# Second attention: keys rounded once, their copy in memory with gaps of zeros that two heads read from two offsets

## Chip, core and metric

One core of a Trainium2 chip runs the whole program. The metric is device time of one execution in microseconds. Before the change three runs took 1791.23, 1793.85 and 1794.28 us, median 1793.85.

## What is computed

Two layers of attention and a mixture of experts follow one another on x of 128 sequences, 64 positions and 128 features. The change touches the second attention alone:

```python
q = proj(query, Wq, bq)      # (128, 16 heads, 64, 8)
k = proj(key, Wk, bk)
v = proj(value, Wv, bv)
A = jnp.einsum('bhtd,bhsd->bhts', q, k)
Brel = jnp.einsum('bhtd,tsd->bhts', q, pos_k)
scores = (A + Brel) / math.sqrt(DK)
m = mask[:, None, :, :] == 0
scores = jnp.where(m, neg, scores)
attn = jax.nn.softmax(scores, axis=-1)
attn = jnp.where(m, 0.0, attn)
x = jnp.einsum('bhts,bhsd->bhtd', attn, v) + jnp.einsum('bhts,tsd->bhtd', attn, pos_v)
```

The query is the normalised x, key and value are projections of `ctx_1024`.

## The kernel before

The program runs in four stages, one after another: first attention with routing, experts, second attention (`phase_c`), last mixture. `phase_c` works in 16 slots of 512 tokens (`NS` slots, `W` tokens, which are `BPS` = 8 sequences of 64). A slot has 8 groups of 4 sequences by 16 query positions (`QB`, `QT`, `GROUPS`).

Scores come out of bf16 matmuls although q and k are f32. Each operand is cut into three bf16 parts whose sum is the f32 value, and six products of parts (`TERMS`) lie along the contraction: 6 terms by 16 features of a pair of heads are 96 partitions (`KT`). For that, the parts of the keys, which lie with 128 features on partitions, must come to lie with the features of one pair of heads on the 16 partitions of each term, the 8 pairs side by side (`k_ops`). This goes by way of memory: SP stores the parts to a scratch tensor and loads them back once for each term (`spread`, L1164 to L1177).

One matmul of L1535 makes the scores of both heads of a pair: its stationary operand has 16 features by 128 columns, 64 keys for the first head and 64 for the second. The first head's columns must be zero in the second head's 8 features, and the other way around. Before the change the zeros are made in arithmetic: ACT writes the keys twice (`keys`, L1250 to L1254), with a scale that is 1 or 0 for each feature (`head_f`) and a bias with the same zeros (`bk_h`), so `k_f` has 1024 columns. All that follows works on 1024 columns: DVE's cast to the first part (`first_part`, L1386), the subtraction of it (`rest`, L1146), DVE's cast to the second part (`second_part`, L1393), the third part as a difference (`third_part`, L1152). In slot 0 DVE does all four, in later slots POOL does the subtractions. The queries take the same steps on 512 columns.

SP does a slot's transfers in one fixed order: load context and mask, then for keys and after them for queries: wait for the first part, store it, wait for the store, three loads (the terms that use part 0); wait for the third part, store parts 1 and 2 in one DMA, wait, three loads. The transfers for slot s + 1 run during slot s. PE starts a slot at L1528, behind the waits for `k_loaded`, `q_loaded` and the mask.

PE's own order in a slot is written out by hand in `body`: the keys of the next slot are projected in group 1, values times probabilities and the position values (L1604) of the slot before in group 2, the queries of the next slot in group 3. So the keys' chain starts early in a slot, the queries' in its middle.

Constants are made once in `AttentionConstants.prepare`, by POOL, beside the experts' matmuls. It also cuts the position keys into parts and loads them by 12 DMAs of 8 partitions each (L1068). In the last stage, SP stores the gates from 8 partitions (L1801).

Of the kernel before, what the change touches and what calls it, by code (L numbers as in the profile page):

```python
# [21 lines left out]
W = TPS * P  # L22
# [956 lines left out]
BPS = W // S  # L979
HP = H // 2  # L980
DP = 2 * HD
QB, QT = 4, 16
GROUPS = (BPS // QB) * (S // QT)
LAG = 2
MASKED, FLOOR = -1e30, -1e29
TERMS = ((0, 0), (0, 1), (0, 2), (1, 0), (1, 1), (2, 0))
# [6 lines left out]
class AttentionConstants:  # L993


    def __init__(self, nc, ctx):
        sb = lambda n, s, d=F32: ctx.enter_context(nc.sbuf_tensor("k_" + n, s, d))
        self.w_f = sb("w_f", [P, 4, D])
        self.w_h, self.w_l = sb("w_h", [P, 2, D], F32R), sb("w_l", [P, 2, D], F32R)
        self.bq, self.bk, self.bk_h = sb("bq", [P, 1]), sb("bk", [P, 1]), sb("bk_h", [P, 2])  # L1000
        self.head_f = sb("head_f", [P, 2])
        self.eye2 = sb("eye2", [P, 2, S], BF16)
        self.eye = sb("eye", [P, P], BF16)
        self.pick = sb("pick", [P, QB, P], BF16)
        self.posk = sb("posk", [KT, S, 2, S], BF16)
        self.posv = sb("posv", [P, (2 * S + 1) * DP])

        self.v = sb("v", [P, BPS, HP, VW])
        self.mask = sb("mask", [P, 2, BPS // 2, S, 2], BF16)
        self.max_t = sb("max_t", [P, 2, P], BF16)  # L1010
        self.tiny = sb("tiny", [P, 1])

    def prepare(self, nc, g, ctx, pool):

        PC = S * S * HD // P
        sb = lambda n, s, d=F32: ctx.enter_context(nc.sbuf_tensor("kp_" + n, s, d))
        sem = lambda n: ctx.enter_context(nc.semaphore("k_" + n))
        pos_f, pos_r, pos_p = sb("pos_f", [P, PC]), sb("pos_r", [P, PC]), sb("pos_p", [P, 3, PC], BF16)
        pick_f = sb("pick_f", [P, QB, P])
        scratch = nc.dram_tensor("k_pos_parts", [3, HD, S * S], BF16).ap()  # L1020
        loaded, zeroed, picked, split, stored, spread, made = map(sem, (
            "loaded", "zeroed", "picked", "split", "stored", "spread", "made"))

# [7 lines left out]
        pool.memset(self.max_t[:].rearrange("p a s -> p (a s)"), 0.0).then_inc(zeroed, 1)  # L1031
        pool.memset(self.tiny[:], 1e-30).then_inc(zeroed, 1)
        pool.memset(pick_f[:], 0.0).then_inc(picked, 1)
        pool.wait_ge(zeroed, 5)
        pool.wait_ge(picked, 1)
        for h in range(2):
            for i in range(2):
                at = (2 + i) * DP + h * HD
                pool.memset(self.v[h * S:(h + 1) * S, :, i::2, at:at + HD], 1.0).then_inc(zeroed, 1)
        pool.wait_ge(zeroed, 9)  # L1040
        for i in range(2):
            rows = pick_f[:].rearrange("p c (h s) -> p c h s", h=2)
            pool.affine_select(out=rows, in_=rows, compare_op=ALU.not_equal, fill=(1.0, -1.0)[i], base=-2 * QB * i,
# [4 lines left out]
        pool.tensor_copy(self.eye[:], g.ident[:]).then_inc(made, 1)  # L1048
        for h in range(2):
            pool.tensor_copy(self.eye2[:, h, :], g.ident[:, 0:S]).then_inc(made, 1)  # L1050
        pool.tensor_tensor(self.bk_h[:], self.head_f[:], self.bk[:].to_broadcast([P, 2]), ALU.mult).then_inc(made, 1)
        pool.tensor_copy(self.w_h[:], self.w_f[:, 0:2, :]).then_inc(made, 1)

        pool.tensor_copy(pos_p[:, 0, :], pos_f[:]).then_inc(split, 1)
# [3 lines left out]
        pool.tensor_copy(pos_p[:, 1, :], pos_r[:]).then_inc(split, 1)  # L1058
        pool.wait_ge(split, 3)
        pool.tensor_tensor(pos_p[:, 2, :], pos_r[:], pos_p[:, 1, :], ALU.subtract).then_inc(split, 1)  # L1060
        pool.wait_ge(made, 6)
        pool.tensor_tensor(self.w_l[:], self.w_f[:, 0:2, :], self.w_h[:].bitcast(F32), ALU.subtract).then_inc(made, 1)
        pool.wait_ge(split, 4)
        pool.dma_start(scratch.rearrange("i d (u n) -> (d u) i n", u=P // HD), pos_p[:]).then_inc(stored, 16)
# [3 lines left out]
                pool.dma_start(self.posk[t * DP + h * HD:t * DP + (h + 1) * HD, :, h, :],  # L1068
                               scratch[i].rearrange("d (t s) -> d t s", s=S)).then_inc(spread, 16)
        pool.wait_ge(spread, 16 * 2 * len(TERMS))  # L1070
        pool.wait_ge(made, 7)


def phase_c(nc, g):
# [4 lines left out]
    with ExitStack() as ctx:  # L1079
        sb = lambda n, s, d=F32: ctx.enter_context(nc.sbuf_tensor("c_" + n, s, d))  # L1080
        sem = lambda n: ctx.enter_context(nc.semaphore("c_" + n))
# [2 lines left out]
        ps_s, ps_t, ps_m, ps_o, ps_z = bank[0:4], bank[4], bank[5], bank[6], bank[7]  # L1084

        q_scratch = nc.dram_tensor("c_q_parts", [3, P, W], BF16).ap()
        k_scratch = nc.dram_tensor("c_k_parts", [3, P, 2 * W], BF16).ap()

        w_f, w_h, w_l, bq, bk_h, head_f = g.k.w_f, g.k.w_h, g.k.w_l, g.k.bq, g.k.bk_h, g.k.head_f
        eye, eye2, pick, posk, posv, v, tiny = g.k.eye, g.k.eye2, g.k.pick, g.k.posk, g.k.posv, g.k.v, g.k.tiny  # L1090
        mask, max_t = g.k.mask, g.k.max_t

# [6 lines left out]
        ctx_f = sb("ctx_f", [P, 2, W])  # L1099
        ctx_h, ctx_l = sb("ctx_h", [P, W], F32R), sb("ctx_l", [P, W], F32R)  # L1100
        mask_i = sb("mask_i", [S, W], I32)
        q_f, k_f = sb("q_f", [P, W]), sb("k_f", [P, BPS, 2, S])
        q_p, k_p = sb("q_p", [P, 3, W], BF16), sb("k_p", [P, 3, BPS * 2 * S], BF16)
        q_ops = sb("q_ops", [KT, 2, HP, BPS // 2, S, 2], BF16)
        k_ops = sb("k_ops", [KT, 2, HP, BPS * 2 * S], BF16)
        sc = sb("sc", [P, 2, 512])
# [38 lines left out]

        def rest(eng, n, i):  # L1146

            f, part = (q_f[:], k_f[:].rearrange("p b h s -> p (b h s)"))[i], (q_p, k_p)[i]
            eng.wait_ge(m["qk_p1"], 2 * n + 2 - i)
            eng.tensor_tensor(f, f, part[:, 0, :], ALU.subtract).then_inc(m["qk_r1"], 1)  # L1150

        def third_part(eng, n, i):  # L1152
            f, part = (q_f[:], k_f[:].rearrange("p b h s -> p (b h s)"))[i], (q_p, k_p)[i]
            eng.wait_ge(m["qk_p2"], 2 * n + 2 - i)
            eng.tensor_tensor(part[:, 2, :], f, part[:, 1, :], ALU.subtract).then_inc(m["qk_p3"], 1)

        with nc.Block() as block:
            @block.sync
            def _(sp):
                def load_inputs(n, par):  # L1160
                    sp.dma_start(ctx_f[:, par, :], g.d["ctxT"][:, bass.ds(n * W, W)]).then_inc(m["ctx_loaded"], 16)
                    sp.dma_start(mask_i[:], g.d["maskT"][:, bass.ds(n * W, W)]).then_inc(m["mask_loaded"], 16)

                def spread(n, par):  # L1164

                    for i, x, store in ((1, k_p, k_scratch), (0, q_p, q_scratch)):
                        stored, loaded = (m["q_stored"], m["q_loaded"]) if i == 0 else (m["k_stored"], m["k_loaded"])
                        for j, (ready, parts) in enumerate((("qk_p1", range(0, 1)), ("qk_p3", range(1, 3)))):
                            sp.wait_ge(m[ready], 2 * n + 2 - i)
                            some = slice(parts.start, parts.stop)  # L1170
                            sp.dma_start(store[some].rearrange("i p n -> p i n"), x[:, some, :]).then_inc(stored, 16)
                            sp.wait_ge(stored, 16 * (2 * n + j + 1))
                            for t, term in enumerate(TERMS):
                                if term[i] in parts:
                                    to = (q_ops[t * DP:(t + 1) * DP, par, :, :, :, :].rearrange("k h b t c -> k h (b t c)"),
                                          k_ops[t * DP:(t + 1) * DP, par, :, :])[i]
                                    sp.dma_start(to, store[term[i]].rearrange("(hp c) n -> c hp n", c=DP)).then_inc(loaded, 16)  # L1177

                load_inputs(0, 0)
                spread(0, 0)  # L1180

                def body(s, par, first, last):
                    if last:
                        return
                    sp.wait_ge(m["v_done"], s + 1)
                    sp.wait_ge(m["mask_ready"], s + 1)
                    load_inputs(s + 1, 1 - par)
                    spread(s + 1, 1 - par)

                slots(sp, body, lambda: None)  # L1190
# [39 lines left out]
            def _(act):  # L1230
# [18 lines left out]

                def keys(n):  # L1250
                    act.wait_ge(m["k_done"], n + 1)
                    for h in range(2):
                        ins = act.activation(k_f[:, :, h, :], ps_z[:].rearrange("p (b s) -> p b s", s=S), ACT.Identity,
                                             bias=bk_h[:, h:h + 1], scale=head_f[:, h:h + 1])  # L1254
                    ins.then_inc(m["k_ready"], 1)

                def values(b):

# [81 lines left out]
            def _(dve):  # L1340
# [43 lines left out]
                    dve.tensor_tensor(xT_l[:], ps_t[:], xT_h[:].bitcast(F32), ALU.subtract).then_inc(m["xT_lo"], 1)  # L1384

                def first_part(n, i):  # L1386
                    f = (q_f[:], k_f[:].rearrange("p b h s -> p (b h s)"))[i]
                    dve.wait_ge(m[("q_ready", "k_ready")[i]], n + 1)
                    if since(n, 1):
                        dve.wait_ge(m[("q_stored", "k_stored")[i]], 32 * n)  # L1390
                    dve.tensor_copy((q_p, k_p)[i][:, 0, :], f).then_inc(m["qk_p1"], 1)

                def second_part(n, i):  # L1393
                    f = (q_f[:], k_f[:].rearrange("p b h s -> p (b h s)"))[i]
# [127 lines left out]
            def _(pe):  # L1522
# [122 lines left out]
                def body(s, par, first, last):  # L1645
                    n = s - 1
                    for i in range(GROUPS):
                        if i == 0:
                            pe.wait_ge(m["k_loaded"], 16 * len(TERMS) * (s + 1))
                            pe.wait_ge(m["q_loaded"], 16 * len(TERMS) * (s + 1))  # L1650
                            pe.wait_ge(m["mask_ready"], s + 1)
                        scores(s, par, i)
# [521 lines left out]
```

## Time and profile before

| | |
|---|---|
| median of three runs | 1793.85 us |
| the profiled execution's own time | 1791.14 us |
| its span, first to last instruction | 1789.1 us |
| PE busy | 1428.0 us (80%) |
| DVE busy | 1215.3 us (68%) |
| ACT busy | 772.2 us (43%) |
| POOL busy | 437.5 us (24%) |
| mean granted clock of PE | 0.896 |
| data moved | 158.78 MB, 89 GB/s over the span |

Busy time is a union over each engine's instructions; issuing DMAs, waiting on semaphores and branches are not in it. The span is 2 us shorter than the execution's own time, which includes what lies before the first and behind the last instruction. In rows of instructions an operand list reads "out<-in"; "<-" behind a gap names what ended the wait, and "issue" stands where the profile shows nothing that was waited for.

### The profile page before, as it was taken

To read this page: it belongs to the slowest core of one execution; us is meant where nothing else is said; L and a number is where in the kernel's file an instruction comes from. 1 tells how busy PE (TensorE), PEld (TensorE's weight loads), DVE (VectorE), ACT (ScalarE), POOL (GpSimd) and SP (SyncE) were. 2 spreads that over 40 slices of the span, in tenths; PEclk is the share of its full clock that TensorE was granted. 3 is DMA by queue.
4 is the path that set the end of the run, shared out by engine and by line. 5 is a ranking of instruction groups with operands and counts; after the bars stand their busy time and mean duration, and the time that the engine had idled before them with its cause. 6 is when DMAs were issued, how large, how long until landed. Compare 5 with 4: busy or idle time off the path is not lost. (4 is left out here: it accounts for less than half of the span.)

```text
span 1789.1 us, 54459 instructions
## 1 busy us (share of the span) xinstructions
PE 1428.0 (80%) x20654; PEld 1187.0 (66%) x20655; DVE 1215.3 (68%) x3797; ACT 772.2 (43%) x1433; POOL 437.5 (24%) x453
## 2 busy tenths in 40 slices
PE   5998998389999915887878777777778569999998
PEld 3777777388998914676767666656667456666665
DVE  4777777546666634787868786877776666666665
ACT  3555555233333313444445444544444334554443
POOL 1355454730000033333333333332410000000000
PEclk8999999589999957788888887988898769999999
DMA  2222221362222256555555454555552033333333
GB/s 84 72 73 75 78 70 45 106 78 68 68 70 67 59 108 116 102 110 96 101 93 102 95 104 95 99 100 93 99 90 45 2 106 123 113 106 106 107 121 104
DMA packets 145526, 158.78 MB, mean 89 GB/s; under 512 B 16500, under 2 KB 99444, under 8 KB 145224
## 3 DMA queue, kind: packets, MB, share of 16 engines
q1 hardware_dynamic: 127656, 132.89, 32.6%
q0 software_dynamic: 9248, 19.25, 4.8%
q10 hardware_dynamic: 8448, 4.20, 0.8%
q8 instruction: 124, 2.03, 0.5%
q14 instruction: 50, 0.41, 0.1%
HBM read 112.80 MB, written 43.45 MB: 87 GB/s over the span
## 5 line engine op out<-in xcount | busy, mean ns | idle before, releaser
L2048 PE MATMUL d_bank<-d_prod,d_w_f 128*128 128x512 f32 x320 | 164.8, 598 | 0.0
L1426 DVE TENSOR_TENSOR c_att<-c_bank,c_pos 32x64 f32<-32x64 f32 x512 | 127.9, 250 | 45.5 <-PE c_bank L1616 23.1
L1535 PEld LDWEIGHTS c_bank<-c_q_ops,c_k_ops 96*128 96x128 bf16 x4096 | 127.4, 99 | 28.4 <-issue 18.0
L971 PE MATMUL e_bank<-w_w,e_hT 128*128 x1152 | 142.8, 278 | 0.2 <-DVE e_hT L928 0.2
L928 DVE TENSOR_SCALAR e_hT<-e_bank,w_b 128x256 f32<-128x256 f32 x288 | 119.4, 477 | 33.0 <-PE e_bank L48 33.0
L1836 ACT ACTIVATE d_hid<-d_bank 128x512 f32<-128x512 f32 x160 | 93.9, 596 | 108.5 <-PE d_bank L48 106.6
L971 PEld LDWEIGHTS e_bank<-w_w,e_hT 128*128 128x128 f32 x1152 | 137.5, 195 | 0.4 <-issue 0.4
L46 PE MATMUL d_bank<-d_xT_h,d_w_h 128*128 128x512 f32 x192 | 137.6, 717 | 0.0
L1269 ACT ACTIVATE c_sc<-c_bank 128x512 f32<-128x512 f32 x128 | 76.3, 596 | 136.6 <-PE c_bank L1544 136.1
L1204 POOL DMA_INDIRECT c_y<-y_slots,c_slot_i x128 | 124.4, 972 | 43.2 <-issue 41.5
L350 POOL DMA_INDIRECT x_slots<-a_xr,a_slot_i x128 | 125.6, 981 | 36.7 <-issue 34.8
L1535 PE MATMUL c_bank<-c_q_ops,c_k_ops 96*128 96x16 bf16 x4096 | 127.1, 180 | 6.5 <-issue 6.5
L1401 DVE TENSOR_REDUCE c_tmax<-c_bank 128x8 f32<-128x512 f32 x128 | 87.2, 681 | 56.1 <-PE c_bank L1554 55.9
L1963 DVE TENSOR_TENSOR d_prod<-d_hid,d_gate_rows 128x512 f32<-128x512 f32 x128 | 87.1, 690 | 54.3 <-ACT d_hid L1836 54.1
L907 ACT ACTIVATE e_xT_h<-e_bank 128x256 fp32r<-128x256 f32 x72 | 27.6, 384 | 198.3 <-PE e_bank L952 198.3
L1274 ACT ACTIVATE c_prob<-c_bank 128x512 f32<-128x512 f32 x128 | 76.2, 595 | 60.7 <-PE c_bank L1568 57.9
L1604 PE MATMUL c_bank<-c_prob,k_posv 128*32 128x32 f32 x4096 | 50.0, 208 | 63.3 <-issue 63.2
L1616 PE MATMUL c_bank<-c_prob,k_v 128*64 128x64 f32 x2048 | 80.7, 245 | 23.3 <-DVE c_att L1426 22.5
L1616 PEld LDWEIGHTS c_bank<-c_prob,k_v 128*64 128x64 f32 x2048 | 76.3, 159 | 33.5 <-DVE c_att L1426 30.0
L1554 PE MATMUL c_bank<-ident,c_sc 128*128 128x128 f32 x512 | 93.9, 313 | 0.0
L1604 PEld LDWEIGHTS c_bank<-c_prob,k_posv 128*32 128x32 f32 x4096 | 45.1, 115 | 67.3 <-issue 66.0
L1544 PE MATMUL c_bank<-c_q_ops,k_posk 96*128 96x32 bf16 x2048 | 84.5, 193 | 6.0 <-issue 6.0
(343 smaller groups left out, 3655.9 us busy)
## 6 DMA issues: line engine op xcount, KB each, us to landing
d_gate_rows<-d_gate_parts SPq DMA_DIRECT2D x128, 256.0 KB, 5.6
c_k_ops<-c_k_parts SPq DMA_DIRECT2D x96, 256.0 KB
c_q_ops<-c_q_parts SPq DMA_DIRECT2D x96, 128.0 KB, 3.6
e_xs<-x_slots SPq DMA_DIRECT2D x72, 128.0 KB, 2.1
y_slots<-e_y SPq DMA_DIRECT2D x72, 128.0 KB, 1.8
c_k_parts<-c_k_p SPq DMA_DIRECT2D x16, 512.0 KB
a_ctx_f<-in_ctxT SPq DMA_DIRECT2D x16, 256.0 KB, 2.8
x<-in_x SPq DMA_DIRECT2D x16, 256.0 KB, 3.0
```

Source lines behind the costliest of these rows:

```text
L46: pe.matmul(out, st_h, mv_h, start=first, stop=False)
L350: pool.indirect_dma_start(g.x_slots, bass.IndirectOffsetOnAxis(ap=slot_i[:, par, t, i:i + 1], axis=0), xr[:, par, t, :], None).then_inc(se ...
L928: ins = dve.tensor_scalar(hT[:, par, c, :], ps_h[par][c // 2][:, c % 2 * SL:(c % 2 + 1) * SL], b1[:, bass.ds(e * FC + c, 1)], 0.0, ALU.add ...
L971: ins = pe.matmul(ps_y[1 - par][:, half * D:(half + 1) * D], hT[:, 1 - par, c, half * P:(half + 1) * P], w2[:, bass.ds(e * (FC * D) + c * ...
L1204: pool.indirect_dma_start(y[:, t, i, :], None, g.y_slots, bass.IndirectOffsetOnAxis(ap=slot_i[:, t, i:i + 1], axis=0)).then_inc(m["fetched ...
L1426: ins = dve.tensor_tensor(att[k * SQ:(k + 1) * SQ, bs, t], out[:, k // 2, :, t], pos[u * SQ:(u + 1) * SQ, :, k, bs].rearrange("p t b -> p ...
L1535: pe.matmul(out[:, b // 2, h, :, b % 2], k_ops[:, par, h, bb * 2 * S:(bb + 1) * 2 * S], q_ops[:, par, h, bb // 2, t0:t0 + QT, bb % 2], sta ...
L1554: ins = pe.transpose(ps_t[:, c * P:(c + 1) * P], sc[:, i % 2, c * P:(c + 1) * P], g.ident[:])
L1604: ins = pe.matmul(ps_z[u * SQ:(u + 1) * SQ, j * w:(j + 1) * w], posv[:, at:at + 2 * DP], prob[:, i::2, :, t, :], start=j == 0 and i == 0, ...
L1616: ins = pe.matmul(ps_o[rows, at:at + S], v[:, bb, h, :], prob[:, h, bb // 2, :, bb % 2], start=b == 0 and h in (0, 2), stop=h % 2 == 1, sk ...
L1836: act.activation(hid[:, u % 2, :], banks(u)[0][:], ACT.Tanh if u < SC else ACT.Gelu, scale=0.5 if u < SC else 1.0).then_inc(m["hid_ready"], 1)
L2048: pe.matmul(ps_out[par][:], w_f[:, at:at + D], prod[:, b, :], start=u == 0, stop=u == UNITS - 1).then_inc(m["prod_free"], 1)
```

## The change

The keys are kept at 512 columns. ACT makes them in one pass with the plain bias; `bk_h` is gone. Casts and subtractions work on 512 columns. The zeros now live in memory: the scratch tensor of the keys' parts is 17 blocks of 64 columns wide (`KEY_ROW`), is filled with zeros once in `prepare`, and every slot's store writes the odd blocks alone. A load for the first head starts at block 1 and reads key, gap, key, gap; a load for the second head starts at block 0 and reads gap, key, gap, key. Each load thus fills 8 partitions, and there are twice as many. Parts 1 and 2 are stored by a DMA each.

```diff
+KEY_ROW = (2 * BPS + 1) * S
...
-        self.bq, self.bk, self.bk_h = sb("bq", [P, 1]), sb("bk", [P, 1]), sb("bk_h", [P, 2])
+        self.bq, self.bk = sb("bq", [P, 1]), sb("bk", [P, 1])
+        self.k_scratch = nc.dram_tensor("c_k_parts", [3, P, KEY_ROW], BF16).ap()
...
+        none = sb("none", [P, KEY_ROW], BF16)
...
+        pool.memset(none[:], 0.0).then_inc(zeroed, 1)
+        pool.wait_ge(zeroed, 6)
+        for i in range(3):
+            pool.dma_start(self.k_scratch[i], none[:]).then_inc(blank, 16)
...
-        q_f, k_f = sb("q_f", [P, W]), sb("k_f", [P, BPS, 2, S])
-        q_p, k_p = sb("q_p", [P, 3, W], BF16), sb("k_p", [P, 3, BPS * 2 * S], BF16)
+        q_f, k_f = sb("q_f", [P, W]), sb("k_f", [P, W])
+        q_p, k_p = sb("q_p", [P, 3, W], BF16), sb("k_p", [P, 3, W], BF16)
...
-                            sp.dma_start(store[some].rearrange("i p n -> p i n"), x[:, some, :]).then_inc(stored, 16)
-                            sp.wait_ge(stored, 16 * (2 * n + j + 1))
+                            if i == 0:
+                                sp.dma_start(store[some].rearrange("i p n -> p i n"), x[:, some, :]).then_inc(stored, 16)
+                            else:
+                                for part in parts:
+                                    to = store[part, :, 0:2 * W].rearrange("p (b h s) -> p b h s", h=2, s=S)[:, :, 1, :]
+                                    sp.dma_start(to, x[:, part, :].rearrange("p (b s) -> p b s", s=S)).then_inc(stored, 16)
+                            sp.wait_ge(stored, 16 * (2 * n + j + 1) if i == 0 else 16 * (3 * n + parts.stop))
...
-                                    to = (q_ops[t * DP:(t + 1) * DP, par, :, :, :, :].rearrange("k h b t c -> k h (b t c)"),
-                                          k_ops[t * DP:(t + 1) * DP, par, :, :])[i]
-                                    sp.dma_start(to, store[term[i]].rearrange("(hp c) n -> c hp n", c=DP)).then_inc(loaded, 16)
...
+                                    for h in range(2 * i):
+                                        at = t * DP + h * HD
+                                        src = store[term[i], :, (1 - h) * S:(1 - h) * S + 2 * W]
+                                        src = src.rearrange("(hp h c) n -> h c hp n", h=2, c=HD)[h]
+                                        sp.dma_start(k_ops[at:at + HD, par, :, :], src).then_inc(loaded, 16)
...
-                    for h in range(2):
-                        ins = act.activation(k_f[:, :, h, :], ps_z[:].rearrange("p (b s) -> p b s", s=S), ACT.Identity,
-                                             bias=bk_h[:, h:h + 1], scale=head_f[:, h:h + 1])
-                    ins.then_inc(m["k_ready"], 1)
+                    act.activation(k_f[:], ps_z[:], ACT.Identity, bias=bk[:]).then_inc(m["k_ready"], 1)
...
-                            pe.wait_ge(m["k_loaded"], 16 * len(TERMS) * (s + 1))
+                            pe.wait_ge(m["k_loaded"], 32 * len(TERMS) * (s + 1))
```

SP's queue in a slot stood like this (`c_k_parts` and `c_q_parts` are the scratch tensors in memory, `c_k_p` and `c_q_p` the parts on chip; the numbers are partitions by what each holds, "x3" three such DMAs in a row):

```order
L1171 DMA c_k_parts<-c_k_p 128x1024
L1172 REGISTER_ALU
L1177 DMA c_k_ops<-c_k_parts 16x8x1024 x3
L1171 DMA c_k_parts<-c_k_p 128x2x1024
L1172 ISA
L1177 DMA c_k_ops<-c_k_parts 16x8x1024 x3
L1171 DMA c_q_parts<-c_q_p 128x512
L1177 DMA c_q_ops<-c_q_parts 16x8x512 x3
```

and stands like this with the change:

```order
L1183 DMA c_k_parts<-c_k_p 128x8x64
L1184 ISA
L1195 DMA c_k_ops<-c_k_parts 8x8x1024 x6
L1183 DMA c_k_parts<-c_k_p 128x8x64 x2
L1184 ISA
L1195 DMA c_k_ops<-c_k_parts 8x8x1024 x6
L1176 REGISTER_ALU
L1179 DMA c_q_parts<-c_q_p 128x512
L1184 REGISTER_ALU
L1189 DMA c_q_ops<-c_q_parts 16x8x512 x3
```

The order of the steps is the same; six loads of 8 partitions stand where three of 16 stood, a store's rows are 64 columns instead of 1024, and the second store is two DMAs. On POOL, in the constants' part, the cleared tile and its three stores (`kp_none` to the scratch tensor) are new:

```order
L1036 MEMSET k_tiny 128x1
L1037 MEMSET kp_pick_f 128x512
L1038 MEMSET kp_none 128x1088
L1041 DMA c_k_parts<-kp_none 128x1088 x3
L1046 MEMSET k_v 64x32x8 x4
L1050 AFFINE_SELECT kp_pick_f<-kp_pick_f 128x512 x2
```

They stand ahead of the work on the position keys, which moves back by as much.

## Rows read from the trace of the kernel before

**Rows 1.** Windows: us; PE, PEld, DVE, ACT, POOL busy (x count); PEclk, DMA share, GB/s.

```profile
640.00:1420.00 780.00, 568.02 (x13943) 490.95 (x13944) 556.48 (x1673) 338.53 (x649) 244.08 (x214) 0.83 0.51 93
```

**Rows 2.** Timeline of PE, first matmul of slots 0, 5, 6, 15: start, duration, what.

```profile
677.32 0.59 PE L1528 MATMUL c_bank<-k_mask,k_eye 128*128 128x512 bf16 x1 [13.88 <-issue]
...
897.08 0.38 PE L1528 MATMUL c_bank<-k_mask,k_eye 128*128 128x512 bf16 x1
...
946.02 0.38 PE L1528 MATMUL c_bank<-k_mask,k_eye 128*128 128x512 bf16 x1
...
1363.78 0.38 PE L1528 MATMUL c_bank<-k_mask,k_eye 128*128 128x512 bf16 x1
```

**Rows 3.** PE's waits, 677 to 1364 us: us in total, times, longest.

```profile
PE c_bank L1604 <- issue: 59.9, 20, 6.7
PE c_bank L1568 <- DVE k_max_t L1413: 32.3, 15, 2.9
PE c_bank L1528 <- issue: 21.8, 7, 13.9
```

**Rows 4.** Timeline of SP's queue in slot 5 (897 to 946 us).

```profile
909.32 0.35 SPq L1171 DMA_DIRECT2D c_k_parts<-c_k_p  x1
911.79 1.28 SPq L1177 DMA_DIRECT2D c_k_ops<-c_k_parts  x3
915.53 0.38 SPq L1171 DMA_DIRECT2D c_k_parts<-c_k_p  x1
921.48 1.25 SPq L1177 DMA_DIRECT2D c_k_ops<-c_k_parts  x3
927.21 0.34 SPq L1171 DMA_DIRECT2D c_q_parts<-c_q_p  x1
933.10 2.56 SPq L1177 DMA_DIRECT2D c_q_ops<-c_q_parts  x3
936.68 0.38 SPq L1171 DMA_DIRECT2D c_q_parts<-c_q_p  x1
938.87 1.25 SPq L1177 DMA_DIRECT2D c_q_ops<-c_q_parts  x3
```

**Rows 5.** Windows: first key batch, store, second batch, gate store, pos loads.

```profile
912.70:919.00 6.30, 2.27 (x188) 2.09 (x176) 4.94 (x15) 2.16 (x5) 4.89 (x5) 0.94 1.06 142
919.00:921.00 2.00, 2.00 (x20) 1.66 (x21) 0.30 (x1) 0.93 (x2) 1.43 (x2) 0.50 0.91 316
922.40:929.90 7.50, 5.56 (x126) 4.70 (x126) 6.57 (x26) 4.01 (x9) 3.92 (x4) 1.00 1.09 133
1512.00:1512.40 0.40, 0.40 (x4) 0.16 (x2) 0.00 (x0) 0.28 (x1) 0.00 (x0) 1.00 0.23 41
368.40:391.40 23.00, 19.34 (x154) 18.96 (x152) 10.12 (x25) 7.11 (x15) 9.50 (x12) 0.93 1.02 78
```

**Rows 6.** Instructions on the tile k_f: duration ns min/median/max.

```profile
L1253 ACT ACTIVATE c_k_f<-c_bank,k_bk_h,k_head_f x32: 767/773/778, 640.1 to 1326.2; 128x512 f32<-128x512 f32 x32
L1391 DVE CAST c_k_p<-c_k_f x16: 693/694/695, 641.5 to 1327.1; 128x1024 bf16<-128x1024 f32 x16
```

**Rows 7.** Instructions on the tile q_f.

```profile
L1247 ACT ACTIVATE c_q_f<-c_bank,k_bq x16: 708/712/723, 663.5 to 1344.9; 128x512 f32<-128x512 f32 x16
L1391 DVE CAST c_q_p<-c_q_f x16: 420/422/427, 664.2 to 1346.8; 128x512 bf16<-128x512 f32 x16
```

**Rows 8.** DMA issues: KB of each, median us to landing.

```profile
c_q_ops<-c_q_parts SPq DMA_DIRECT2D x96, 128.0 KB, 3.6
```

**Rows 9.** Windows 902 to 908 us; timeline of PE, score transposes of slot 5.

```profile
902.00:908.00 6.00, 5.95 (x80) 4.63 (x81) 4.43 (x15) 2.23 (x4) 0.00 (x0) 0.50 0.01 1
...
904.55 1.10 PE L1554 MATMUL c_bank<-ident,c_sc 128*128 128x128 f32 x4
...
909.20 0.64 PE L1554 MATMUL c_bank<-ident,c_sc 128*128 128x128 f32 x4
```

**Rows 10.** Timeline of PE, position matmuls of slot 5.

```profile
917.84 1.15 PE L1604 MATMUL c_bank<-c_prob,k_posv 128*32 128x32 f32 x73 [4.04 <-issue]
```

More of the change, by code:

```diff
@@ L1020, in prepare @@
         scratch = nc.dram_tensor("k_pos_parts", [3, HD, S * S], BF16).ap()
+        none = sb("none", [P, KEY_ROW], BF16)
+        blank = sem("blank")
         loaded, zeroed, picked, split, stored, spread, made = map(sem, (
@@ L1033, in prepare @@
         pool.memset(pick_f[:], 0.0).then_inc(picked, 1)
-        pool.wait_ge(zeroed, 5)
+        pool.memset(none[:], 0.0).then_inc(zeroed, 1)
+        pool.wait_ge(zeroed, 6)
+        for i in range(3):
+            pool.dma_start(self.k_scratch[i], none[:]).then_inc(blank, 16)
         pool.wait_ge(picked, 1)
@@ L1039, in prepare @@
                 pool.memset(self.v[h * S:(h + 1) * S, :, i::2, at:at + HD], 1.0).then_inc(zeroed, 1)
-        pool.wait_ge(zeroed, 9)
+        pool.wait_ge(zeroed, 10)
         for i in range(2):
@@ L1050, in prepare @@
             pool.tensor_copy(self.eye2[:, h, :], g.ident[:, 0:S]).then_inc(made, 1)
-        pool.tensor_tensor(self.bk_h[:], self.head_f[:], self.bk[:].to_broadcast([P, 2]), ALU.mult).then_inc(made, 1)
         pool.tensor_copy(self.w_h[:], self.w_f[:, 0:2, :]).then_inc(made, 1)
@@ L1060, in prepare @@
         pool.tensor_tensor(pos_p[:, 2, :], pos_r[:], pos_p[:, 1, :], ALU.subtract).then_inc(split, 1)
-        pool.wait_ge(made, 6)
+        pool.wait_ge(made, 5)
         pool.tensor_tensor(self.w_l[:], self.w_f[:, 0:2, :], self.w_h[:].bitcast(F32), ALU.subtract).then_inc(made, 1)
@@ L1070, in prepare @@
         pool.wait_ge(spread, 16 * 2 * len(TERMS))
-        pool.wait_ge(made, 7)
+        pool.wait_ge(blank, 16 * 3)
+        pool.wait_ge(made, 6)
 def phase_c(nc, g):
@@ L1086, in phase_c @@
         q_scratch = nc.dram_tensor("c_q_parts", [3, P, W], BF16).ap()
-        k_scratch = nc.dram_tensor("c_k_parts", [3, P, 2 * W], BF16).ap()
-        w_f, w_h, w_l, bq, bk_h, head_f = g.k.w_f, g.k.w_h, g.k.w_l, g.k.bq, g.k.bk_h, g.k.head_f
+        k_scratch = g.k.k_scratch
+        w_f, w_h, w_l, bq, bk = g.k.w_f, g.k.w_h, g.k.w_l, g.k.bq, g.k.bk
         eye, eye2, pick, posk, posv, v, tiny = g.k.eye, g.k.eye2, g.k.pick, g.k.posk, g.k.posv, g.k.v, g.k.tiny
@@ L1146, in rest @@
         def rest(eng, n, i):
-            f, part = (q_f[:], k_f[:].rearrange("p b h s -> p (b h s)"))[i], (q_p, k_p)[i]
+            f, part = (q_f[:], k_f[:])[i], (q_p, k_p)[i]
             eng.wait_ge(m["qk_p1"], 2 * n + 2 - i)
@@ L1152, in third_part @@
         def third_part(eng, n, i):
-            f, part = (q_f[:], k_f[:].rearrange("p b h s -> p (b h s)"))[i], (q_p, k_p)[i]
+            f, part = (q_f[:], k_f[:])[i], (q_p, k_p)[i]
             eng.wait_ge(m["qk_p2"], 2 * n + 2 - i)
@@ L1170, in spread @@
                             some = slice(parts.start, parts.stop)
-                            sp.dma_start(store[some].rearrange("i p n -> p i n"), x[:, some, :]).then_inc(stored, 16)
-                            sp.wait_ge(stored, 16 * (2 * n + j + 1))
+                            if i == 0:
[5 more added lines that the diff above has]
+                            sp.wait_ge(stored, 16 * (2 * n + j + 1) if i == 0 else 16 * (3 * n + parts.stop))
                             for t, term in enumerate(TERMS):
                                 if term[i] in parts:
-                                    to = (q_ops[t * DP:(t + 1) * DP, par, :, :, :, :].rearrange("k h b t c -> k h (b t c)"),
-                                          k_ops[t * DP:(t + 1) * DP, par, :, :])[i]
-                                    sp.dma_start(to, store[term[i]].rearrange("(hp c) n -> c hp n", c=DP)).then_inc(loaded, 16)
+                                    if i == 0:
+                                        to = q_ops[t * DP:(t + 1) * DP, par, :, :, :, :].rearrange("k h b t c -> k h (b t c)")
+                                        sp.dma_start(to, store[term[i]].rearrange("(hp c) n -> c hp n", c=DP)
+                                                     ).then_inc(loaded, 16)
+                                    for h in range(2 * i):
[3 more added lines that the diff above has]
+                                        sp.dma_start(k_ops[at:at + HD, par, :, :], src).then_inc(loaded, 16)
                 load_inputs(0, 0)
@@ L1386, in first_part @@
                 def first_part(n, i):
-                    f = (q_f[:], k_f[:].rearrange("p b h s -> p (b h s)"))[i]
+                    f = (q_f[:], k_f[:])[i]
                     dve.wait_ge(m[("q_ready", "k_ready")[i]], n + 1)
                     if since(n, 1):
-                        dve.wait_ge(m[("q_stored", "k_stored")[i]], 32 * n)
+                        dve.wait_ge(m[("q_stored", "k_stored")[i]], (32, 48)[i] * n)
                     dve.tensor_copy((q_p, k_p)[i][:, 0, :], f).then_inc(m["qk_p1"], 1)
                 def second_part(n, i):
-                    f = (q_f[:], k_f[:].rearrange("p b h s -> p (b h s)"))[i]
+                    f = (q_f[:], k_f[:])[i]
                     dve.wait_ge(m["qk_r1"], 2 * n + 2 - i)
```

## The prediction

> **What bounds the kernel now.** The windows by stage come first: the stretch that the change touches, the second attention from 640 to 1420 us, is 780 of 1789 us, and in it PE is busy 568 us at a mean granted clock of 0.83, DVE 556 us, the DMA engines half of the time [rows 1]. No engine is full, so what ends a slot must be read from waits. The starts of the 16 slots are next: the first matmul with the mask stands at 677.32 for slot 0 and at 1363.78 for slot 15, so 15 slots take 686.5 us, 45.8 us each; the slot that I follow below runs from 897.08 to 946.02 [rows 2]. PE's waits over that stretch say what a slot is made of: 59.9 us inside the position matmuls of L1604 put down to "issue" (no semaphore is waited for there), 32.3 us for DVE's copied maxima, and 21.8 us at L1528, the gate of a slot, where PE waits for the spread keys and queries [rows 3]. The gate's first wait, 13.9 us, is slot 0's; the other six add up to 7.9 us. So in 6 of 15 slots PE already stands at the gate for a moment: **the DMA chain that spreads keys and queries has hardly any slack.**
>
> That chain is the timeline of SP, one queue in one order: store the keys' first part, three loads, store the other two parts, three loads, then the same for the queries [rows 4]. Two facts in it matter. First, a store issued behind loads waits for them: the second key store is issued at 915.53 but SP only gets past it at 921.48, and the first query store, issued at 927.21, lets SP go on at 933.10. The windows say why: from 912.70 to 919.00 and from 922.40 to 929.90, the two batches of key loads, the DMA engines are busy all the time (1.06 and 1.09) at only 142 and 133 GB/s, and the store behind the first batch then moves at 316 GB/s with less [rows 5]. Second, the key loads are that slow because of where they go: each writes 16 partitions, the stores read 128. A batch is 3 x 256 KB, 786 KB in 6.3 us, 125 GB/s, beside the gather of y in the second (7.5 us).
>
> **The change, part by part.** The key arithmetic halves: 512 columns instead of 1024. ACT makes one pass of 0.71 (as for the queries) instead of two of 0.77, DVE's casts take 0.42 for 0.69, and POOL's two subtractions shrink in the same way [rows 6, 7]. Per slot ACT gives back 0.83 and DVE 0.54 us. POOL has no one waiting for its subtractions but DVE's next cast and SP; what reaches the chain is the first store, earlier by 0.77 + 0.27 = 1.0 us. The second store is ready earlier by more, but it stands behind the first batch anyway.
>
> The key stores keep half of their bytes (128 KB a part) but cut them into 1024 rows of 128 bytes a part instead of 128 rows of 2 KB; parts two and three are now two DMAs. No row of a hardware queue with 128-byte rows stands in the views, so bounds: nothing (fewer bytes), up to the rate of the pos table's loads, which are 128-byte rows too, 12 x 64 KB in the 23 us from 368.40 to 391.40, 34 GB/s, so 128 KB in 3.8 us [rows 5]. Those were issued by POOL and shared the engines with the experts' traffic; nearer is the store of now, 2.47 us from issue to SP's next step. I take 0.5 us more for the first and nothing for the others, which overlap with loads.
>
> The key loads are the large term. The bytes stay 786 KB a batch, since the copy in memory still has its zeros, but each of the three loads becomes two **of 8 partitions each**. The rate by partitions: 128 give 316 GB/s, 16 give 125, and the store of the gates, which reads 8 partitions (16 KB), shows 41 GB/s in a window a little longer than itself [rows 5]. Bounds: as now (6.3 and 7.5 us a batch) if something other than the partitions sets the rate; 19.2 us a batch at 41 GB/s. I take half of today's rate, 12.6 and 15.0 us, since 16 to 8 partitions at an unchanged pace of each is nearest to both rows: 62 GB/s, with the start-up of a 16 KB transfer taken out of the 41.
>
> The Trainium skill speaks against this part (SBUF — State Buffer, "Door 1: The DMA port swizzle"): a DMA's bandwidth goes by how many of 16 SBUF ports its partitions reach, some 27.2 GB/s each, and 8 neighbouring partitions reach two. By it a batch would take 14.4 us, an estimate, and the sum would end some 20 us later; the trace agrees in kind, 125 GB/s at 16 partitions where the page has 109.
>
> Now the chain in the slot at 897.08, every step with today's gap from [rows 4, 5]. First store 909.32 - 1.0 = 908.3; landed after 2.5 + 0.5 at 911.3; six issues of 0.43 run beside the data, which starts 0.9 later at 912.2 and ends at 924.8. The second store moves behind it in 2.0, SP passes it 0.5 later at 927.3. Second batch 928.2 to 943.2. The first query store has been issued by then (its data is ready at 927.2, SP is free at 929.9) and lets SP go 3.2 after the loads end, as today (929.9 to 933.10): 946.4. Three issues of 0.85 to 949.0; second query store, ready long before, 2.2 to 951.2; three issues to 952.4. Today the last issue ends at 938.87 + 1.25 = 940.1. **The chain ends 12.3 us later.** Two waits of now are eaten up in that: SP's 4.5 us for the queries' first part, 1.0 for the second. A query load lands in 3.6 us [rows 8], so 943.7 against a start at 946.02 leaves 2.3 us here; with six slots at the gate already I take 1.5 on average. So 10.8 us a slot, 162 us for 15. Slot 0's chain has the same two batches in front of it: 10 us.
>
> The gate wait makes PE idle about 10 us ahead of each slot. From 902 to 908, after a wait, the granted clock was 0.50, the level of 1.2 GHz, and four transposes took 1.10 us; at 909.20 they took 0.64 [rows 9]. The slot's first two groups and the key product then run at the lower level, ahead of the keys that start the chain; about half of the slots begin at full clock now. Estimate 1 us a slot, 15 us. What is saved elsewhere (ACT, DVE, the 59.9 us of issue waits, should some go) is inside the slot and lies beside the chain: worth nothing while the gate is late. If the gate were early again, it would be DVE's 0.54 us.
>
> In the constants' part POOL clears one more tile and issues three more stores, against one small multiplication less, beside the experts' matmuls, where POOL does nothing else and nobody waits for it before the second attention. Their 0.84 MB at the stores' 316 GB/s can hold up an expert's load by 3 us: 0 to 3, I take 2.
>
> Sum against the profiled execution, 1791.1 us: 162 + 10 + 15 + 2 = 189 less about 10 for chains that wait for the queries' own data in slots with late matmuls: **1970 us**. The profiled run is 2.7 us under the median of the runs, 1793.85, well inside the step.
>
> **The rivals.** *The loads keep their rate* (the bound is on the reading side, or two loads of 8 run on different engines at once): then the chain ends no later, and the 0.54 us of DVE, on which PE waits 32.3 us in these slots, come back: 15 x 0.5 = 8 us less, 1784. It decides at this point: the chain can grow by 1.5 us before the gate closes, so with the waits eaten both batches must stay under 13.8 + 3 = 17 us together instead of 27.6. For it: a load's pace might be set by its rows of 2 KB, which stay. Against: three rows at 128, 16 and 8 partitions, falling together.
>
> *PE's own instruction waits grow with the bursts.* The wait in L1604 lies inside the first burst of key loads, 4.04 us until 917.84 in this slot [rows 10]. With bursts twice as long they can push the queries' product past the chain's own lateness; 5 us a slot more, 75 us: 2045. Against: the chain leaves PE 10 us of room. The Trainium skill (Runtime: NRT & Kernel Launch, "Instruction fetch mechanics") says that crossing a block of instructions is mostly hidden; the 59.9 us say that here it isn't.
>
> *The small rows of the stores cost.* At 34 GB/s three parts are 11.5 us a slot, some 8 more than I took on the chain: 120 us, 2090. The Trainium skill (DMA: Bandwidth & Descriptors, "Specifications") names 512 bytes as the least for line rate, below which a transfer reads before it writes; no run shows yet how dear that is here.
>
> **How the numbers follow.** Forecast 0.62, rates kept 0.12 (0.07 faster, 0.05 about the same), instruction waits 0.16, small rows 0.10. A measurement of this kernel tells 0.2% from no change. Low end: if batches only grow by half (9.5 and 11.3), the chain is 4 us late, 1870; high end 2070, which takes in a batch at 49 GB/s (2040) and the second rival. Faster 0.07, same 0.05, slower 0.88.
>
> **What would show it.** Right: windows of a key batch at about 60 GB/s and 13 to 15 us; PE's wait at the gate line in every slot, 8 to 12 us; slots of 55 to 58 us; the L1604 waits no longer what ends a slot. Wrong: batches of 6 to 7 us, or a slot that ends on something else than the gate.

## The result, and the profile after

The changed kernel takes 1885.83 us, median of four runs (1881.35 to 1891.59), against 1793.55 us (1791.23 to 1794.28) of the kernel before beside it: a ratio of 1.0519, 95% interval 1.0481 to 1.0556. It is slower, as forecast and inside the range, but by 92 us where 176 were forecast.

The profiled execution took 1881.94 us (1791.14 before), its span is 1880.2 us. The first view is the windows of the second attention after the change; columns as in [rows 1].

```profile
640.00:1510.00 870.00, 574.96 (x13940) 493.75 (x13940) 521.53 (x1665) 325.56 (x631) 211.98 (x212) 0.81 0.45 76
```

The stretch is 90 us longer than in [rows 1], though DVE is busy 35 us less, POOL 32 and ACT 13. PE is busy 7 us more. So no engine's work has become the bound. The timeline of PE says where a slot begins: the first matmul with the mask of slots 0, 5, 6 and 15, as in [rows 2].

```profile
680.83 0.58 PE L1543 MATMUL c_bank<-k_mask,k_eye 128*128 128x512 bf16 x1 [20.96 <-issue]
...
934.67 0.59 PE L1543 MATMUL c_bank<-k_mask,k_eye 128*128 128x512 bf16 x1 [10.83 <-issue]
...
987.21 0.58 PE L1543 MATMUL c_bank<-k_mask,k_eye 128*128 128x512 bf16 x1 [9.56 <-issue]
...
1455.64 0.58 PE L1543 MATMUL c_bank<-k_mask,k_eye 128*128 128x512 bf16 x1 [6.63 <-issue]
```

Slot 0 starts 3.5 us later than before, and 15 slots take 774.81 us, 51.65 each instead of 45.76. 15 x 5.89 = 88.4 us and the 3.5 of slot 0 make 91.9; the profiled execution is longer by 90.8 us. So the whole loss lies in the second attention, nearly all of it in the slots. PE stands before its first matmul each time; the view of its waits over these slots (us in total, times, longest) puts that first:

```profile
PE c_bank L1543 <- issue: 138.8, 16, 21.0
PE c_bank L1619 <- issue: 37.9, 20, 4.2
PE c_bank L1583 <- DVE k_max_t L1428: 25.0, 14, 2.0
```

L1543 is the gate (L1528 in [rows 3]): 138.8 us in all 16 slots, where it was 21.8 in 7. The position matmuls (L1619, before L1604) wait less than before, 37.9 for 59.9. What the gate waits for is seen in the timeline of SP's queue in the slot that starts at 934.67, to be laid beside [rows 4]:

```profile
944.63 0.38 SPq L1183 DMA_DIRECT2D c_k_parts<-c_k_p  x1
948.19 2.03 SPq L1195 DMA_DIRECT2D c_k_ops<-c_k_parts  x6
950.26 1.00 SPq L1183 DMA_DIRECT2D c_k_parts<-c_k_p  x2
963.40 2.02 SPq L1195 DMA_DIRECT2D c_k_ops<-c_k_parts  x6
965.56 0.35 SPq L1179 DMA_DIRECT2D c_q_parts<-c_q_p  x1
977.23 1.25 SPq L1189 DMA_DIRECT2D c_q_ops<-c_q_parts  x3
978.52 0.43 SPq L1179 DMA_DIRECT2D c_q_parts<-c_q_p  x1
982.29 1.25 SPq L1189 DMA_DIRECT2D c_q_ops<-c_q_parts  x3
```

The last query loads are issued by 983.54, and PE starts the next slot at 987.21, 3.67 us behind, about the time that one load needs to land [rows 8]. The stores of parts 1 and 2, issued at 950.26, hold SP until 963.40; the first query store, issued at 965.56, until 977.23. Both wait behind a batch of key loads. The windows of the two batches, as in [rows 5]:

```profile
949.10:960.20 11.10, 6.57 (x245) 5.54 (x234) 8.16 (x29) 6.02 (x10) 8.57 (x10) 1.00 0.74 114
964.30:975.70 11.40, 9.39 (x182) 8.02 (x181) 9.35 (x24) 5.38 (x15) 1.16 (x1) 0.85 0.56 78
```

786 KB in 11.1 and 11.4 us are 71 and 69 GB/s, where 16 partitions gave 125. The share of busy DMA engines fell with it, from 1.06 and 1.09 to 0.74 and 0.56: **about half of the engines have nothing to do while the chain waits.** The 0.74 holds POOL's gather of y, which now runs beside the first batch. Multiplied out, the engines work as long as before: 0.56 x 11.4 x 16 is 102 engine-us, 1.06 x 6.3 x 16 was 107. The trace's records of single DMA packets say the same: in the second batch after the change 8 or 9 packets are in flight for most of the time, where 16 to 18 were in the first batch before, and a packet of 2 KB takes 0.26 us (median) for 0.28. The records of packets overlap a little, so a share can pass 1. A load of 8 partitions is not moved at a lower pace by each engine; fewer engines take part. The Trainium skill (DMA: Bandwidth & Descriptors, "Why a DMA increments its semaphore by 16 and not by 1") says that a transfer is dealt to the largest number of engines, up to 16, that divides the slowest dimension of both sides; for 8 partitions that is 8, and the 0.56 agrees.

The arithmetic came out as read off [rows 6, 7]. Instructions on the tile k_f after the change:

```profile
L1270 ACT ACTIVATE c_k_f<-c_bank,k_bk x16: 687/687/689, 637.3 to 1412.3; 128x512 f32<-128x512 f32 x16
L1406 DVE CAST c_k_p<-c_k_f x16: 426/426/507, 638.0 to 1413.8; 128x512 bf16<-128x512 f32 x16
```

### The profile page after: what moved, and what is told of

The parts are those of the page before. It is cut to its first block and busy times, and to the rows that moved or that the text cites. A ratio compares the mean times of both kernels' runs of the same rounds, so it can differ in the third digit from the quotient of the medians.

```text
span 1880.2 us, 54593 instructions
## 1 busy us (share of the span) xinstructions
PE 1432.9 (76%) x20654; PEld 1187.6 (63%) x20655; DVE 1183.6 (63%) x3797; ACT 761.5 (40%) x1417; POOL 410.4 (22%) x456
## 5 line engine op out<-in xcount | busy, mean ns | idle before, releaser
L1543 PE MATMUL c_bank<-k_mask,k_eye 128*128 128x512 bf16 x128 | 60.7, 474 | 138.8 <-issue 138.8
L1428 DVE CAST k_max_t<-c_bank 16x128 bf16<-16x128 f32 x128 | 33.9, 265 | 133.3 <-PE c_bank L1577 129.1
L1543 PEld LDWEIGHTS c_bank<-k_mask,k_eye 128*128 128x128 bf16 x128 | 14.7, 115 | 142.0 <-issue 142.0
L1631 PE MATMUL c_bank<-c_prob,k_v 128*64 128x64 f32 x2048 | 82.0, 246 | 25.1 <-DVE c_att L1441 20.3
L1569 PE MATMUL c_bank<-ident,c_sc 128*128 128x128 f32 x512 | 98.4, 324 | 0.0
```

The source lines that it names most:

```text
L1569: ins = pe.transpose(ps_t[:, c * P:(c + 1) * P], sc[:, i % 2, c * P:(c + 1) * P], g.ident[:])
L1631: ins = pe.matmul(ps_o[rows, at:at + S], v[:, bb, h, :], prob[:, h, bb // 2, :, bb % 2], start=b == 0 and h in (0, 2), stop=h % 2 == 1, sk ...
```

## The experiments

Nine kernels, each against runs of the kernel before on the same chip. The theory: key loads of 8 partitions move at half the rate, and the chain of SP that they lengthen sets every slot. The rivals: the short rows of the stores cost it, or PE's own instruction waits do; and of the rate, that it goes by the number of partitions alone, by the number of loads, or also by which partitions they are.

**e1_split: the kernel before, each key load cut into two of 8 partitions; nothing else of the change.**

```diff
-    to = (q_ops[...], k_ops[t * DP:(t + 1) * DP, par, :, :])[i]
-    sp.dma_start(to, store[term[i]].rearrange("(hp c) n -> c hp n", c=DP)).then_inc(loaded, 16)
+    if i == 0:
+        sp.dma_start(q_ops[...], store[term[i]].rearrange("(hp c) n -> c hp n", c=DP)).then_inc(loaded, 16)
+    for h in range(2 * i):
+        at = t * DP + h * HD
+        src = store[term[i]].rearrange("(hp h c) n -> h c hp n", h=2, c=HD)[h]
+        sp.dma_start(k_ops[at:at + HD, par, :, :], src).then_inc(loaded, 16)
```

> The kernel before, with nothing of the change but this: each key load of 16 partitions is cut into two of 8. Theory (8 partitions a load halve the rate, the chain gates the slot): key batches of 11 to 13 us instead of 6.3 to 7.5, the gate wait in nearly every slot, about 1890 us like the changed kernel or a few us more, since keys are still worked on in 1024 columns. Rival small rows (the changed kernel's 128-byte rows in the stores cost its time): no such rows here, so 1790 to 1800. Rival issues (twelve loads instead of six are what costs): also slower, but the batch would be set by SP's issues, 6 x 0.43 = 2.6 us, and not by the data.

Measured: 1878.48 us, ratio 1.052 (1.0467 to 1.0573). The windows of its second key batch in two slots:

```profile
811.80:821.90 10.10, 8.15 (x159) 6.77 (x158) 7.59 (x26) 5.00 (x12) 1.16 (x1) 0.93 0.54 90
761.60:773.10 11.50, 9.55 (x156) 8.01 (x155) 7.74 (x26) 5.42 (x13) 1.88 (x2) 0.80 0.58 92
```

The cut of the loads alone brings the whole loss, with batches about as long, the same half share, and 103.9 us of waits at the gate. The gaps of zeros, the short rows and the cleared scratch tensor aren't needed for it. The shorter arithmetic of the change, which e1 doesn't have, makes no difference either: behind a late gate it is worth nothing, as the prediction said.

**e2_one_offset: the change, with loads of 16 partitions from one offset.** It leaves out the zeros between the heads, so its scores mix the two heads of a pair; bytes, stores and arithmetic are those of the change.

```diff
-    for h in range(2 * i):
-        ...
+    if i == 1:
+        src = store[term[i], :, S:S + 2 * W].rearrange("(hp c) n -> c hp n", c=DP)
+        sp.dma_start(k_ops[t * DP:(t + 1) * DP, par, :, :], src).then_inc(loaded, 16)
```

> The changed kernel with three loads of 16 partitions a batch, all rows read from one offset (so both heads of a pair get the first head's columns: the zeros between heads are left out of the scores). Stores in 128-byte rows and the shorter key arithmetic stay. Theory: the batches are back at 6.3 to 7.5 us and the gate wait is gone, 1780 to 1795 us, at best 10 us under the kernel before. Rival small rows: stays at 1870 to 1890. Rival issues: 1780 to 1795.

Measured: 1784.7 us, ratio 0.9963 (0.9938 to 0.9989). The windows of its two key batches in a slot:

```profile
911.90:918.90 7.00, 2.97 (x195) 2.79 (x185) 3.06 (x10) 2.10 (x5) 5.66 (x7) 0.85 1.13 145
922.20:929.00 6.80, 5.39 (x126) 4.56 (x124) 5.92 (x23) 3.33 (x7) 2.06 (x2) 1.00 1.07 141
```

With 16 partitions the loss is gone, the share is back above 1, and the rest of the change, its 128-byte rows included, is worth 0.4%. The short rows aren't the cause. e1 and e2 meet from both sides: the loss is the loads' alone.

**e3_apart and e4_apart_before: another place for the same rows.** The order of the 96 rows along the contraction is free, if queries, keys and position keys agree. Here a term's 16 rows lie six partitions apart instead of side by side, in the changed kernel (e3, shown) and in the kernel before (e4, with `k_ops[t:KT:len(TERMS), par, :, :]` for its loads of 16).

```diff
-    pool.dma_start(self.posk[t * DP + h * HD:t * DP + (h + 1) * HD, :, h, :],
+    at = t + h * HD * len(TERMS)
+    pool.dma_start(self.posk[at:min(KT, at + HD * len(TERMS)):len(TERMS), :, h, :],
...
-    to = q_ops[t * DP:(t + 1) * DP, par, :, :, :, :].rearrange("k h b t c -> k h (b t c)")
+    to = q_ops[t:KT:len(TERMS), par, :, :, :, :].rearrange("k h b t c -> k h (b t c)")
...
-    at = t * DP + h * HD
+    at = t + h * HD * len(TERMS)
...
-    sp.dma_start(k_ops[at:at + HD, par, :, :], src).then_inc(loaded, 16)
+    sp.dma_start(k_ops[at:min(KT, at + HD * len(TERMS)):len(TERMS), par, :, :], src).then_inc(loaded, 16)
```

> The changed kernel with the 16 rows of a term six partitions apart instead of next to one another, for queries, keys and position keys alike (the contraction does not mind the order). Loads still have 8 partitions, and there are still twelve. Theory that neighbouring partitions share a way into the chip's memory: key batches of 4 to 6 us, the gate wait gone, 1750 to 1790 us. Rival that 8 partitions mean half of the DMA engines and that this sets the rate, or rival issues: as the changed kernel, batches of 11 to 12 us and 1880 us.

> The kernel before with the 16 rows of a term six partitions apart. If neighbouring partitions share a way in, key batches of 3 to 4 us instead of 6.3 to 7.5, less waiting at the gate and shorter waits inside the position matmuls: 1740 to 1785 us. If the engines or the reading side set the rate, 1790 to 1800.

Measured: e3 1737.16 us, ratio 0.9719 (0.9677 to 0.9761); e4 1745.89 us, 0.9753 (0.9703 to 0.9802). The key batches took 6.4 and 6.2 us in e3 (4 to 6 were expected) and 3.7 and 5.1 in e4 (3 to 4 expected), and e3 came out below its range. So the number of partitions is not all: with the place of the rows alone changed, for keys and queries alike, the same 8-partition loads no longer gate the slot, and both kernels beat the one before. Nor is it the number of loads, as e3 issues twelve a slot like the changed kernel. Between e3 and e4 these intervals overlap; e8 and e9 below settle which is ahead.

**e5_split_first and e6_split_second: e1 with only one of the two batches cut.** e5 cuts the loads of part 0, e6 those of parts 1 and 2.

```diff
-    for h in range(2 * i):
+    if i == 1 and not (term[i] == 0):
+        sp.dma_start(k_ops[t * DP:(t + 1) * DP, par, :, :], ...).then_inc(loaded, 16)
+    for h in range(2 * i if term[i] == 0 else 0):
```

> The kernel before, only the first key batch of a slot (the three loads of part 0) cut into loads of 8 partitions. Theory: that batch takes about 11.5 us instead of 5.8, so everything behind it on SP moves by some 6 us, of which about 4 us are the wait for the queries' first part and 2.5 us the wait for their third part (97 us over 15 slots before, 1.4 us in the changed kernel): 0 to 2 us a slot, 1795 to 1825 us. Rival (a longer batch hurts PE directly, by its instruction reads, and not by the chain's end): half of the changed kernel's loss, 1835 to 1845, with longer waits in the position matmuls.

> The kernel before, only the second key batch of a slot (the three loads of parts 1 and 2) cut into loads of 8 partitions. Theory: 11.4 us instead of 7.3 for it, 4 us more on the chain against the same 6.5 us of waits: 0 to 1 us a slot, 1790 to 1815 us, and the loss of both halves together (85 us) is much more than the sum of the two alone. Rival: half of the loss, 1825 to 1845.

Measured: e5 1815.01 us, ratio 1.0151 (1.012 to 1.0182); e6 1811.39 us, 1.0133 (1.0102 to 1.0164). One batch costs 25 or 22 us, both 86 (e1). PE's waits in e5:

```profile
PE c_bank L1536 <- issue: 54.8, 15, 14.0
PE c_bank L1612 <- issue: 40.1, 21, 4.2
```

and in e6:

```profile
PE c_bank L1612 <- issue: 59.0, 21, 6.1
PE c_bank L1536 <- issue: 44.9, 14, 14.3
```

Two things follow. The costs don't add: a longer chain first eats SP's waits for the queries' parts (97.1 us over 15 slots before, see below). They are 13.9 us in e5 and 65.7 in e6, while SP's waits for its stores grow from 207.6 to 344.7 and 276.5, so more than half of the growth in e5 and nearly half in e6 goes into waits that stood there anyway. And the waits inside the position matmuls (L1612 here) shrink where the first batch leaves half of the engines free, from 59.9 to 40.1, but not where only the second does (59.0).

**e7_apart_one_offset: e3 with loads of 16 partitions from one offset.** As in e2 the zeros between the heads are left out.

```diff
-    for h in range(2 * i):
-        ...
+    if i == 1:
+        src = store[term[i], :, S:S + 2 * W].rearrange("(hp c) n -> c hp n", c=DP)
+        sp.dma_start(k_ops[t:KT:len(TERMS), par, :, :], src).then_inc(loaded, 16)
```

> The kernel with rows six partitions apart and the change, but three loads of 16 partitions a batch, all from one offset (the zeros between heads are left out of the scores). If 8 partitions mean half of the DMA engines, and that is what keeps its batches at 6.3 us once the partitions lie apart: batches of 3.5 to 4.5 us as in the kernel before with rows apart, and a DMA share near 1 in them; the whole at 1725 to 1740, as the gate no longer bounds. If not: 6 us.

Measured: 1738.13 us, ratio 0.9725 (0.9694 to 0.9755). The window of a first batch:

```profile
888.70:893.30 4.60, 1.80 (x111) 1.64 (x99) 2.08 (x10) 1.15 (x3) 3.59 (x5) 1.00 0.95 215
```

The batch is shorter than with 8 partitions (4.6 us for 6.9 in e8), if a little longer than the 3.5 to 4.5 expected; the second takes 5.3 us at a share of 0.85. The time is that of e3: once the rows lie apart, the two offsets cost nothing that these runs show, as the gate isn't what ends a slot.

**e8_apart_again and e9_apart_before_again: e3 and e4 side by side in five rounds.**

> The changed kernel with rows six partitions apart once more, in five rounds beside the next kernel, to resolve whether the change is a gain once its loads no longer gate a slot. Theory: what the change gives back per slot (DVE 0.54, ACT 0.83 us, less work in the chain ahead of the first store) is then worth 5 to 10 us: 1733 to 1740 us, 0.3 to 0.6% under the next kernel. Rival: batches of 6.3 instead of 3.6 us on half of the engines take it back, the two within 0.2%.

> The kernel before with rows six partitions apart, once more in five rounds: 1740 to 1749 us by the theory, 5 to 10 us over the kernel above; by the rival within 4 us of it.

Measured: e8 1734.31 us, ratio 0.9677 (0.9647 to 0.9707); e9 1746.85 us, 0.974 (0.9712 to 0.9767). e8, the change with its rows six apart, beats both kernels, and with the loads out of the way the change is worth 12.5 us, 0.7% (the two intervals don't meet), more than the 5 to 10 us expected. The windows of the two key batches of a slot in e8:

```profile
887.80:894.70 6.90, 4.38 (x136) 3.69 (x133) 3.59 (x14) 3.32 (x6) 5.29 (x6) 1.00 0.71 182
898.10:904.10 6.00, 5.41 (x127) 4.89 (x121) 5.16 (x20) 3.49 (x9) 1.16 (x1) 1.00 0.54 163
```

and in e9:

```profile
888.40:892.00 3.60, 0.87 (x79) 0.76 (x67) 3.46 (x11) 2.16 (x5) 3.03 (x3) 1.00 0.80 226
895.80:901.20 5.40, 4.59 (x62) 3.61 (x60) 5.13 (x20) 2.93 (x4) 4.18 (x5) 0.50 0.79 200
```

Loads of 8 partitions leave half of the engines free here too (0.54 for 0.79), but the work on the engines is halved: 0.54 x 6.0 x 16 is 52 engine-us, where it was 102, and a packet of 2 KB takes 0.08 us (median) for 0.26. PE's waits tell what is left. In e8, from 677 to 1360 us:

```profile
PE c_bank L1584 <- DVE k_max_t L1429: 44.4, 22, 2.6
PE c_bank L1620 <- issue: 30.8, 33, 2.4
PE c_bank L1632 <- DVE c_att L1442: 24.8, 14, 2.4
...
PE c_bank L1544 <- issue: 5.3, 2, 4.8
```

and in e9, same stretch:

```profile
PE c_bank L1569 <- DVE k_max_t L1414: 41.9, 20, 2.8
PE c_bank L1605 <- issue: 41.7, 21, 3.4
PE c_bank L1617 <- DVE c_att L1427: 21.1, 15, 1.9
PE c_bank L1576 <- DVE c_xn L1373: 20.3, 10, 8.6
```

The gate is nearly gone in both. What e9 has and e8 hasn't is the wait for the normalised x of the next slot (c_xn, 20.3 us), which comes out of the gather of y; POOL starts that gather behind its two subtractions, which take 1.2 us each in e8 and 2.1 in e9. The other runs go the same way: the six with keys of 1024 columns have 13.9 to 20.7 us of this wait over their slots, those with 512 at most one wait, of 6.1 us. With the 11 us more at the position matmuls, less some 16 that e8 waits longer at other lines, that leaves 15 us, near the 12.5; this is read from the waits, and no run takes it apart.

## Why the forecast held in direction and missed in size

**The key loads (the large term): right in kind, too high in size.** Half of today's rate was taken, 12.6 and 15.0 us a batch; 11.1 and 11.4 were measured, 5.1 us less together. That is the term of the sum that was mis-sized. Beside the 6.3 us of a batch without the gather of y, both grew 1.8-fold and not twofold, which is 2.7 of the 5.1 us. The other 2.4 are in the second: it doubled all of today's 7.5 us, and the 1.2 by which they pass 6.3 lie beside the gather of y, which isn't cut and in the changed kernel runs beside the first batch, since POOL's subtractions are short:

```profile
950.16 0.97 POOL L1222 DMA_INDIRECT c_y<-y_slots,c_slot_i  x1
...
958.99 0.95 POOL L1222 DMA_INDIRECT c_y<-y_slots,c_slot_i  x1 [0.30 <-issue]
```

The rule set against this term (the Trainium skill, SBUF — State Buffer, "Door 1: The DMA port swizzle": bandwidth by the ports that partitions reach) gave 14.4 us a batch, an estimate; the measured 69 to 71 GB/s lie above its 54. The runs with rows six apart agree with it in kind and not in size: by its table 8 such rows reach six to eight ports, an estimate of 163 to 218 GB/s, and e8 shows 114 and 131. Both the number of engines and the place of the rows count; the share tells the first, the engine-us the second.

The reason given for the half, an unchanged pace of each partition, holds only among neighbouring rows: in e3 and e8 loads of as many partitions take 6.0 to 6.9 us a batch when these lie apart. That half came near is in part luck, since with neighbouring rows the number of engines and the stretch of partitions that a load reaches halve together; no run tells which of the two sets the rate there. The 316 GB/s that the prediction set beside these loads for 128 partitions are all the traffic of that window; the store's own 512 KB in 2.0 us are at most 262. Only the 2 us of the zero fill hung on it.

**The chain, step by step.** From the first key store to the end of the last issue the prediction had 908.3 to 952.4, 44.1 us; the trace has 944.63 to 983.54, 38.9. In order, forecast and measured:

| step | forecast, us | measured, us |
|---|---|---|
| first store until the first loads are issued | 3.0 | 3.6 |
| first batch, with 0.9 of start | 13.5 | 12.0 |
| stores of parts 1 and 2 let SP pass | 2.5 | 3.2 |
| second batch, with 0.9 of start | 15.9 | 12.3 |
| first query store behind it | 3.2 | 1.5 |
| three issues | 2.6 | 1.3 |
| second query store | 2.2 | 3.8 |
| three issues | 1.2 | 1.3 |

So 5.1 of the 5.2 us too many lie in the two batches; the other steps cancel. The first store, with its short rows, was given 0.5 us more than today's 2.5 and took 1.1 more. The first store was expected 11.2 us behind the start of the slot and came at 10.0. So from the start of the slot the last issue ends at 48.9 us, where it was 43.0 before: not quite 6 us later, where 12.3 were forecast.

Of the signs that the prediction named for being right, the gate wait in every slot is there (7.9 us on average over 15 slots, 8 to 12 forecast), and the position matmuls wait less than the gate does; the batches of 13 to 15 us and the slots of 55 to 58 us are not. The result lies near the low end of the range, 1870, which was worked out with a second batch of 11.3 us.

**The waits that are eaten: right.** SP's waits in the kernel before, from 677 to 1364 us, were

```profile
SPq L1177 <- DMA c_q_parts<-c_q_p: 106.3, 30, 6.5
SPq L1177 <- DMA c_k_parts<-c_k_p: 101.3, 27, 6.7
SPq L1171 <- DVE c_q_p L1391: 59.7, 15, 6.9
SPq L1171 <- POOL c_q_p L1155: 37.4, 14, 6.5
```

and after the change, from 677 to 1460 us,

```profile
SPq L1195 <- DMA c_k_parts<-c_k_p: 216.7, 30, 15.5
SPq L1189 <- DMA c_q_parts<-c_q_p: 207.7, 30, 12.9
...
SPq L1179 <- DVE c_q_p L1406: 1.4, 1, 1.4
```

The 97.1 us that SP waited for the queries' parts became 1.4; the waits for stores that stand behind loads doubled. These 6.5 us a slot are part of why one cut batch costs so little (e5, e6).

**The clock term (15 us): too high.** The lower level at the start of a slot is there; the score transposes of the slot that starts at 987.21 show 1.10 and later 0.64, as in [rows 9]:

```profile
989.28 1.10 PE L1569 MATMUL c_bank<-ident,c_sc 128*128 128x128 f32 x4
...
993.10 0.64 PE L1569 MATMUL c_bank<-ident,c_sc 128*128 128x128 f32 x4
```

But the mean granted clock of the stage only went from 0.83 to 0.81, PE's busy time from 568.0 to 575.0 us, and the first key store didn't come later behind the start of a slot.

**Slot 0 and the constants (12 us): 3.5 measured.** The keys of slot 0 were made at 637.3 where they were made at 640.1 [rows 6], so the zero fill held up nothing that shows: its three stores landed in 2.8 us each (median). From there to the first matmul it is 43.5 us instead of 37.2, 6.3 more for the 10 taken.

The sum by the measured sizes: 15 x 5.9 for the slots, 3.5 for slot 0. The forecast had 15 x 10.8, 10, 15, 2 and 10 off.

**The rivals.** That the loads keep their rate is refuted by e1 and by the windows after. That PE's instruction waits grow is refuted: they shrank. That the small rows cost is refuted by e2. The bound that the first rival named, some 17 us for both batches, is in keeping with the runs: 22.5 us closed the gate in every slot, and in e8 some 13 us left it open.

**Left open.** Why the waits of the position matmuls follow the first batch's hold on the DMA engines (instruction reads that share them would fit) wasn't tried. The prediction took the 59.9 us for such reads; no run shows that they are, so they speak neither for nor against the rule that it quotes beside them. Nor was it tried which spacing of rows is best, only six and one.

## What to carry to other kernels

A transfer's bytes don't tell its price: read the share of busy DMA engines beside the rate, as a full share at a low rate points to where the partitions lie, and half a share to how few of them one DMA has. Before work is cut for an engine that isn't the bound, price what the cut does to the queue that gates the stage; here 35 us of DVE work were saved and the kernel took 92 us longer. Where the order of rows along a contraction is free, choose it for the transfers: that alone brought 2.6%, and turned the change from a loss of 5.2% into a gain on top.

## What the runs showed of the hardware

Batches of the same 786 KB went to chip memory at 68 to 78 GB/s with 8 neighbouring partitions a DMA (after, e1), 105 to 125 with 16 neighbours (before, e2), 114 to 131 with 8 rows six apart (e3, e8), 146 to 218 with 16 rows six apart (e4, e7, e9), some of them beside the gather of y. Rows six apart took SP longer to issue, though, 4.2 us for six loads in the slot of e8 whose windows stand above, against 2.0 after the change. Stores with rows of 128 bytes, 128 KB each, cost the chain about 1 us more than stores with rows of 2 KB and twice the bytes, and nothing that e2's total shows.
